# Mixture of experts on one core: void places in the expert lists, bounded DMAs, and fewer blocks that wait for all additions ahead

**Profile.** One profiled execution on the slowest core, in us unless ns is written; L12 is line 12 of the kernel. 1 busy time (PEld: TensorE's weight loads), 2 busy tenths in 40 slices (PEclk: granted clock), 3 DMA queues, 4 the chain that ended last, 5 costly groups with the idle time before them and its releaser, 6 DMA issues.

```text
span 1509.8 us, 25299 instructions
## 1 busy us (share of the span) xinstructions
PE 1338.6 (89%) x6912; PEld 989.5 (66%) x6913; DVE 972.3 (64%) x2077; ACT 913.0 (60%) x1842; POOL 378.7 (25%) x592
## 2 busy tenths in 40 slices
PE   5989999998689999999999999999985768899976
PEld 4958888887665656656566565665652347677765
DVE  4247777776668977777777777777766643333332
ACT  4123333342368889888898888988985643333322
POOL 0002222221000031011110111101145036667665
PEclk9899999999699999999999999999996689999998
DMA  5013222228252543435434354343455187678766
GB/s 153 1 63 106 98 97 97 97 90 280 69 147 63 124 109 66 130 78 126 105 65 127 80 126 105 63 127 82 98 123 117 32 241 137 121 145 156 136 124 106
DMA packets 96813, 166.46 MB, mean 110 GB/s; under 512 B 25339, under 2 KB 33659, under 8 KB 95459
## 3 DMA queue, kind: packets, MB, share of 16 engines
q1 hardware_dynamic: 64992, 113.69, 26.8%
q0 software_dynamic: 27136, 46.23, 17.7%
q10 hardware_dynamic: 4611, 5.74, 1.5%
HBM read 62.71 MB, written 52.58 MB: 76 GB/s over the span
## 4 chain that ended last, share of the span: by engine, by line
PE 57%; DMA 14%; DVE 9%; issue 8%; ACT 6%; POOL 4%; POOLq 1%; ACTq 0%; DVEq 0%; SPq 0%
PE banks L208 10%; DMA out_dram<-plain,score_bias 10%; PE banks L210 10%; PE banks L209 10%; PE banks L990 8%; PE banks L954 5%; PE banks L974 5%; DVE plain L1438 3%; ACT plain L704 2%; ACT banks L694 2%; POOL plain L547 1%; DMA h_rows<-plain 1%; POOL out_dram L559 1%; PE banks L867 1%; PE banks L934 1%
## 5 line engine op out<-in xcount | busy, mean ns | idle before, releaser
L208 PE MATMUL banks<-parts 128*128 128x512 f32 (+6 forms) x1108 | 436.2, 394 | 32.9 <-DVE plain L1527 9.0
L209 PE MATMUL banks<-parts 128*128 128x512 f32 (+6 forms) x1108 | 421.1, 380 | 0.0
L210 PE MATMUL banks<-parts 128*128 128x512 f32 (+6 forms) x1108 | 421.0, 380 | 0.0
L1438 DVE TENSOR_REDUCE plain<-banks 128x1 f32<-128x512 f32 x512 | 329.3, 683 | 62.3 <-PE banks L954 59.1
L694 ACT ACTIVATE banks<-banks,plain 128x512 f32<-128x512 f32 x512 | 339.2, 663 | 46.6 <-DVE plain L1438 43.9
L704 ACT ACTIVATE plain<-banks 128x1024 f32<-128x1024 f32 x256 | 262.6, 1026 | 40.0 <-PE banks L974 32.7
L208 PEld LDWEIGHTS banks<-parts 128*128 128x128 f32 (+1 forms) x1108 | 212.9, 192 | 76.2 <-issue 36.1
L210 PEld LDWEIGHTS banks<-parts 128*128 128x128 f32 (+1 forms) x1108 | 212.3, 192 | 39.9
L209 PEld LDWEIGHTS banks<-parts 128*128 128x128 f32 (+1 forms) x1108 | 213.4, 193 | 33.9
L954 PE MATMUL banks<-parts 96*128 96x512 f32 x512 | 207.5, 444 | 26.6 <-ACT banks L694 25.7
L974 PE MATMUL banks<-parts 104*128 104x512 f32 x512 | 176.9, 427 | 25.6 <-ACT plain L704 24.6
(11 more groups left out here) (184 smaller groups left out, 1634.0 us busy)
## 6 DMA issues: line engine op xcount, KB each, us to landing
parts<-parts SPq DMA_DIRECT2D x384, 128.0 KB, 2.3
plain<-in_x_dram SPq DMA_DIRECT2D x32, 256.0 KB, 2.6
out_dram<-plain SPq DMA_DIRECT2D x32, 256.0 KB, 2.0
h_rows<-plain SPq DMA_DIRECT2D x32, 256.0 KB, 2.0
parts<-h_rows SPq DMA_DIRECT2D x8, 1024.0 KB, 5.5
parts<-plain SPq DMA_DIRECT2D x8, 1024.0 KB, 4.6
out_dram<-plain POOLq DMA_DIRECT2D x16, 512.0 KB
parts<-expert_weights ACTq DMA_DIRECT2D x4, 1024.0 KB, 17.5
```

The source lines that it names most:

```text
L208: pe.matmul(out, stat[0], mov[0], start=first, stop=False)
L209: pe.matmul(out, stat[0], mov[1], start=False, stop=False)
L210: return pe.matmul(out, stat[1], mov[0], start=False, stop=last)
L1438: dve.tensor_reduce(nmx[:, k, t:t + 1], bank[SB[t]][:], AX.X, ALU.max, negate=True).then_inc(q["f_max"], 1)
```

**Starting point.**

| | before |
|---|---|
| device time, median of 3 runs | 1524.28 us (1523.93 to 1524.84) |
| span of the profiled execution | 1509.8 us |
| mean granted TensorE clock in it | 0.953 |
| PE busy | 1338.6 us (89%) |
| DVE busy | 972.3 us (64%) |
| ACT busy | 913.0 us (60%) |
| POOL busy | 378.7 us (25%) |

**Reference program.**

```python
gate = softmax(x @ W_gate + b_gate, axis=-1)
top_g, top_i = top_k(gate, 2)
combine = sum(one_hot(top_i, 8) * top_g[..., None], axis=2)
expert_out = einsum('bsd,edf->bsef', x, W_experts) + b_experts
moe_out = einsum('bsef,bse->bsf', expert_out, combine)
return attn_out + moe_out          # and the residual x is added outside
```

**Change tried.** Places without a record now hold the number VOID = 8192, which lies beyond the 4096 rows. The gather and the addition carry a bounds check and leave such rows out. The filler records, their scatters, their arithmetic on VectorE and the two waits for them go. `order` is built anew: a block waits for all additions ahead only if it is the first of its expert (or the first past the last expert); before, the last block of an expert did so too, and the last block of the list always did. All other blocks wait only for the addition four blocks earlier (at least for the first).

```diff
@@ names, constants
-        NF = 2
-        zrecs = sb("filler_records", [P, NF, 2])
-        zslots = sb("filler_slots", [P, NF, NE], U32)
+        VOID = 2 * B * S
@@ SyncE, read_list
-                for k in range(NF):
-                    sp.wait_ge(q[f"z_scat{k}"], 16 * NE)
@@ GpSimd, ahead of the last two places and expert_hi
-            def place_fillers():
-                for k in range(NF):
-                    for e in range(NE):
-                        pool.indirect_dma_start(out=slot_dram, out_offset=bass.IndirectOffsetOnAxis(ap=zslots[:, k, e:e + 1], axis=0),
-                                                in_=zrecs[:, k, :], in_offset=None, bounds_check=NB * P - 1,
-                                                oob_is_err=False).then_inc(q[f"z_scat{k}"], 16)
...
-            place_fillers()
             place(B - 1, 0)
@@ GpSimd, fetch
                 pool.indirect_dma_start(out=rows[i % 4], out_offset=None, in_=h2_dram,
-                                        in_offset=bass.IndirectOffsetOnAxis(ap=lst[:, i, 0:1].bitcast(U32), axis=0)).then_inc(q[f"m_rows{i % 4}"], 16)
+                                        in_offset=bass.IndirectOffsetOnAxis(ap=lst[:, i, 0:1].bitcast(U32), axis=0), bounds_check=B * S - 1,
+                                        oob_is_err=False).then_inc(q[f"m_rows{i % 4}"], 16)
@@ GpSimd, add
-                if i == NB - 1:
-                    pool.wait_ge(q["m_done"], i)
-                elif i:
+                if i:
                     pool.wait_ge(q["m_done"], pool.value_load(order[0:1, i:i + 1], min_val=1, max_val=NB))
                     pool.sem_inc(q["pool_went_on"], 1)
                 pool.wait_ge(q["m_y"], i + 1)
                 pool.indirect_dma_start(out=out_rows, out_offset=bass.IndirectOffsetOnAxis(ap=lst[:, i, 0:1].bitcast(U32), axis=0),
-                                        in_=ysb[i % 4], in_offset=None, compute_op=ALU.add).then_inc(q[f"m_added{i % 4}"], 16)
+                                        in_=ysb[i % 4], in_offset=None, bounds_check=B * S - 1, oob_is_err=False,
+                                        compute_op=ALU.add).then_inc(q[f"m_added{i % 4}"], 16)
@@ VectorE, in the first batch
-                is_end, alone = row[:, 0:NB], row[:, NB:2 * NB - 1]
-                then(dve.tensor_tensor(alone, is_end[:, 0:NB - 1], is_end[:, 1:NB], ALU.max))
-                then(dve.tensor_scalar(alone, alone, 3.0, -3.0, ALU.mult, ALU.add))
-                then(dve.tensor_tensor(alone, alone, kk[:, 0:NB - 1], ALU.add))
-                then(dve.tensor_scalar(order[:, 0:NB - 1], alone, 1.0, None, ALU.max))
+                is_first, after = row[:, 0:NB], row[:, NB:2 * NB]
+                then(dve.tensor_scalar(after, is_first, 3.0, -3.0, ALU.mult, ALU.add))
+                then(dve.tensor_tensor(after, after, kk[:], ALU.add))
+                then(dve.tensor_scalar(order, after, 1.0, None, ALU.max))
...
                 then(dve.memset(lst, 0.0))
-                then(dve.tensor_scalar(lst[:, :, 0].bitcast(U32), iot[:].bitcast(U32), 1023, None, ALU.bitwise_and))
-                then(dve.memset(zrecs[:], 0.0))
+                then(dve.memset(lst[:, :, 0].bitcast(I32), VOID))
...
-            def fillers():             # 8 small operations, at head 9
-            def filler_slots():        # 6 small operations, at head 10
```

More of the change, by code:

```diff
@@ L167, in program @@
         assert 6 * NT + 4 * NB <= B * W
-        tok = sb("token_numbers", [P, NT])
         iot = sb("count_int", [P, NB], I32)
@@ L195, in program @@
         in_list in_be ew_moved in_ew0 in_ew1 in_ew2 in_ew3 in_ew4 in_ew5 in_ew6 in_ew7 m_early_hi m_ehi m_elo m_rows0 m_rows1
-        m_rows2 m_rows3 m_tr m_hi m_hT m_full m_sum m_y m_added0 m_added1 m_added2 m_added3 m_done z_scat0 z_scat1 f_att_out x1_out0 x1_out1 x1_out2 x1_out3
+        m_rows2 m_rows3 m_tr m_hi m_hT m_full m_sum m_y m_added0 m_added1 m_added2 m_added3 m_done f_att_out x1_out0 x1_out1 x1_out2 x1_out3
         h2_out0 h2_out1""".split()
@@ L441, in _ @@
             pool.tensor_copy(kk[:], iot[:]).then_inc(q["made_count"], 1)
[L442 to L448, removed]
             def rstd(mo, ln, i, slot):
@@ L492, in _ @@
             pool.iota(rec[:, :, :, 1].bitcast(I32), pattern=[[0, 2], [P, NT]], base=0, channel_multiplier=1).then_inc(q["r_tokens"], 1)
-            pool.iota(zrecs[:, :, 0].bitcast(I32), pattern=[[P, NF]], base=0, channel_multiplier=1).then_inc(q["r_tokens"], 1)
-            pool.wait_ge(q["r_tokens"], 2)
+            pool.wait_ge(q["r_tokens"], 1)
             pool.wait_ge(q["r_zeroed"], 16)
@@ L1257, in logits @@
                 dve.wait_ge(q["in_bg"], 16)
-                dve.wait_ge(q["made_count"], 6)
+                dve.wait_ge(q["made_count"], 3)
                 then(dve.tensor_tensor(t_lg, glog[:], every(bg_all[:]), ALU.add))
@@ L1291, in _ @@
             small = [row[:, 7 * NT + NE * i:7 * NT + NE * (i + 1)] for i in range(4)]
-            count, limit, full_part = (row[:, 3 * NT + NE * i:3 * NT + NE * (i + 1)] for i in (1, 2, 3))
             run, blk, start, base = (t_in, t_lg)[(NT - 1).bit_length() % 2], small[0], small[1 + NE.bit_length() % 2], small[3]
@@ L1354, in block_experts, with block_firsts @@
                 then(dve.tensor_scalar(bexp, row[:, 0:NB], -1.0, None, ALU.add))
-            def block_ends():
+            def block_firsts():
                 big = area(plain, 3 * C * D + T * D + NT * NE, NB, NE)
-                is_end = row[:, 0:NB]
+                is_first = row[:, 0:NB]
                 then(dve.tensor_tensor(big, kk[:].unsqueeze(2).broadcast_to([P, NB, NE]), ends.unsqueeze(1).broadcast_to([P, NB, NE]), ALU.is_equal))
-                then(dve.tensor_reduce(is_end, big, AX.X, ALU.max))
+                then(dve.tensor_reduce(is_first, big, AX.X, ALU.max))
@@ L1374, in list_zero @@
                 dve.sem_inc(q["r_zero"], 1)
-            def fillers():
[L1380 to L1392, removed]
@@ L1394, in filler_slots @@
-            def filler_slots():
[L1395 to L1405, removed]
@@ L1408, in _ @@
             ROUTING = {"H3": (logits,), "N0": (first_choice,), "N1": (second_choice,), "V1": (from_prefix,)}
             LATER = {0: over_tiles_1, 1: over_tiles_2, 2: over_tiles_3, 3: first_blocks_1, 4: first_blocks_2, 6: places, 7: first_records,
-                     8: second_records, 9: fillers, 10: filler_slots, 11: block_experts, 12: block_ends, 13: block_order, 14: list_zero}
+                     8: second_records, 11: block_experts, 12: block_firsts, 13: block_order, 14: list_zero}
             def split(b, item, n, hn, bank_in, opening=False):
```

**Estimate beforehand.** The prediction took GpSimd's queue to set the end in two stretches, the expert stage and the end of self-attention. Its terms, 24 + 8 + 1 = 33 us, took 1524.3 us to 1491 us, range 1479 to 1504 us.

**After the run.** Faster: a run takes 2.5% less time than it did.

| | before | after |
|---|---|---|
| device time, median | 1524.11 us (1521.80 to 1524.84, 4 runs) | 1485.56 us (1484.74 to 1486.84, 4 runs) |
| ratio | | 0.9753, 95% interval 0.9742 to 0.9765 |
| span of the profiled execution | 1509.8 us | 1483.4 us (its device time 1485.0 us) |

The change takes 38.5 us off the median, 2.5%. The two traces show only 26.4 us of it (1509.8 less 1483.4). So the profiled execution of before was shorter than any timed one, and its rows may not show all that the change removes. The first experiment follows that up.

The account below looks back on a forecast made before the run.

Parts of the forecast that it names:

- nine waits that go: Expert stage, GpSimd's queue: nine additions lose waits of 2.95 us less the usual 0.30 us gap, about 24 us.
- the weight casts that come earlier: End of self-attention: without 16 filler scatters GpSimd casts sooner, VectorE waits less; up to 10 us, counted as 8 us.
- VectorE's filler arithmetic: Filler arithmetic that VectorE drops, mostly hidden behind TensorE: 1 us.
- The bounds check: Gathers and additions on GpSimd's queue: no cost counted, as filler scatters with a check take 0.98 us like record scatters.
- The rival that the prediction named: Expert stage: check adds 0.4 us to each of 144 gathers and additions, 58 us, so 1549 us; slower had chance 0.05.

Follow-up runs that it names:

- The first experiment: The kernel before, timed and profiled once more with no edit: 1518.67 us (1514.62 to 1523.81, 10 runs).

**Why the prediction came close in the sum, and where its terms were off.**

The prediction was 1491 us: 24 us from nine waits that go (at the last block of each expert and of the list), 8 us from the weight casts that come earlier, 1 us from VectorE's filler arithmetic. The kernel took 1485.56 us, within the range, 38.5 us less than before instead of 33. That the sum came so close is luck: the waits gave 8 us less than forecast and the fillers 8 us more, and of two terms that the sum did not have one cost 6 us and the other gave about 8 us.

**Main cause.** Two causes of like size, the nine waits that went and the row of 16 filler scatters that went, both on the path that the prediction named. With the old waits put back alone, the kernel took 1501.80 us, 16.2 us more; with only the 16 filler scatters issued again, writing nothing, it took 1501.27 us, 15.7 us more. The traces place the gain in the same way: of the 38.8 us between a second profile of the kernel before (1522.2 us) and that of the kernel after (1483.4 us), 17.7 us lie in the expert stage, 19.7 us in the stretch in which the fillers were issued, and 1.4 us ahead of it. A third, smaller part shows only as a difference between two runs.

**The waits: mechanism right, 24 us forecast, 16.2 us measured.** The step that failed is that each removed wait would give back nearly its full length because TensorE was as fast as GpSimd's queue. In the trace with the old waits put back, these nine additions stood still for 25.1 us together, in the trace after for 3.8 us, so 21.3 us went. But 4.9 us came back at other additions: 1.7 us at the nine waits that stayed (21.7 to 23.4 us) and 3.2 us at additions that do not wait for all ahead of them. That leaves 16.4 us.

The second of these parts comes with TensorE's clock, which the prediction did not have. At an expert's first block GpSimd still stops, and this also delays the gather behind it. In one case TensorE then stood still for 1.97 us, and in the stretch behind (1284 to 1288 us) its granted clock was 0.58, most of it at the lower level of 1.2 GHz; its matmuls came every 0.43 us instead of every 0.23 us. The addition four blocks on waited 1.94 us for its own result. In the kernel after this happened behind four of the nine waits that stayed (1.83 to 2.02 us each), with the old waits put back behind two of them (1.68 and 1.93 us). Where the clock stayed at 1.00 behind such a wait, the addition four blocks on waited less than 0.5 us. Why the clock fell behind some of these waits and not behind others was not shown.

**The bounds check: forecast free, measured 6.1 us.** The prediction held that it costs nothing, because the filler scatters, which had one, took 0.98 us like the record scatters without. But these move 8 bytes a row from a tile of two words, and the gather's issue is another case: the kernel before with only the check added took 1527.44 us against 1521.35 us, and its gather 1.044 us against 0.995 us. Of the 6.1 us, 3.9 us are the longer instructions themselves. A price read from another instruction was taken for this one's. The rival that the prediction named, that the check lengthens each gather and addition on GpSimd's queue, had the right mechanism, at 0.05 us a gather instead of 0.4 us.

**The void rows: not in the prediction, about 8 us.** Of two kernels that both have the check and the old waits, the one with void rows had an expert stage of 294.5 us and the one with filler rows of 302.5 us. Its additions were preceded by 68.4 us of idle time instead of 76.0 us. Most of this sits at four waits that became 1.0 to 2.1 us shorter, and ahead of three of them the traces have the landing of the addition waited for: 3.50 and 3.55 us instead of 4.52 and 4.72 us at the last blocks of two experts, 2.72 instead of 4.93 us at the last block but one of the list. This is a difference between two runs, which differ in the fillers too, and was not isolated; how many void places these blocks hold is not shown. The stage went from 296.3 us before over 302.5 us (check) and 294.5 us (void rows) to 278.6 us (fewer waits). These three steps add up whatever their causes, so the sum confirms none of them; but in five more traces of kernels with the changed expert stage it took 276.1 to 277.7 us, so steps of this size are clear of its spread.

**The fillers: 8 us forecast, 15.7 us measured, and in most profiles by another mechanism.** The step that failed is that the row of scatters costs only by making the casts late. The prediction read from the profile that the fillers hold GpSimd's queue, that the casts come late and that VectorE waits and is slowed beside them. That exists: with GpSimd held as long by arithmetic and no scatter, the kernel took 1495.51 us, 9.9 us more than the change. VectorE's subtraction took 7.83 us beside GpSimd's casts and 1.22 us without. The Trainium skill, "SBUF — State Buffer", section "Who interferes with whom", says that an instruction of VectorE with two inputs in SBUF contends with a GpSimd instruction that reads SBUF; this subtraction is such a one, and the trace agrees (7.83 against 1.22 us).

But in the three further profiles of kernels with the row (the kernel before again, the same with the bounds check, and the changed kernel with the scatters put back) something else happened. While GpSimd issued the row of scatters, the engines that wait for TensorE stood still, VectorE for 20.4 to 22.2 us; afterwards it waited for no cast, and its subtraction took 1.68 to 2.00 us. The recorded profile of before, the only one that the prediction could read, was an execution of 1509.8 us without this standstill; timed runs of before took 1514.6 to 1525.7 us. Scatters that write nothing do it too (1501.27 us), they do it in a batch where GpSimd has nothing urgent to do (1502.76 us), eight do it less (1490.09 us), and sixteen with gaps of GpSimd arithmetic between them do not (1485.89 us). So the change gained about twice what its own profile of before could show here: against that profile the stretch with the fillers became 10.4 us shorter, against the second one 19.7 us.

**The filler arithmetic: 1 us forecast, nothing seen.** GpSimd's first addition came at 499.5 us instead of 500.0 us and its second at 547.6 us instead of 546.8 us.

**What stays open.** What the row of scatters occupies inside the chip is not shown. The same section of that page, "Who interferes with whom" in the Trainium skill's "SBUF — State Buffer", lists TensorE's read ports as shared with no other engine; the runs show TensorE and the engines behind it held up beside GpSimd's row of scatters, but not at which port or queue. Nor do they show whether TensorE itself is stopped or only its results come late: its weight loads came with gaps of up to 2.69 us for which the profile shows no reason. Full DMA engines are not it: with the row in the second batch, they were busy for 2% of the time from 566 to 579 us, while VectorE and ScalarE stood still. In the expert stage GpSimd issues its gathers and additions back to back too, two in some 3.24 us, and no wait marked "remote" shows there; whether larger rows, the slower pace or something else makes the difference was not tested. That all timed runs of before had the standstill was not shown either; of three profiles, one of them with the bounds check added, two had it, and the third was of an execution shorter than any timed one.

**What to carry to other kernels.**

Look at the span of a profile beside the timed runs before trusting its rows: when it is 12 us short, some wait of the timed runs is not in it. Look twice at a row of small indirect scatters that GpSimd issues without a break while TensorE is on the critical path; in this kernel, putting other work of that queue in between or leaving the row out took its cost away. When a wait is taken out of a pipeline whose stages run at one pace, count what the remaining waits pass on a few blocks later, look at the granted clock behind them, and take the price of a changed instruction from that instruction itself.

**What the runs showed of the hardware that was not expected.**

- Beside sixteen indirect scatters issued every 1.29 us, engines that wait for TensorE stood still for some 20 us, even with every place out of bounds; issued every 3.05 us they cost nothing (1502.76 against 1485.89 us).
- A bounds check lengthens the issue of a gather of 128 rows of 2 KB on GpSimd from 0.995 to 1.044 us, and that of an accumulating scatter from 1.584 to 1.587 us.
- Behind a wait in which TensorE stood still for 1.97 us, its granted clock was 0.58 from 1284 to 1288 us, and the addition four blocks later waited 1.94 us; behind other such waits the clock stayed at 1.00 and that wait did not come.
